# Chunked scan: seven levels of masked matmuls, four of them with stacked source rows read back through DRAM

**Profiler page.** How to read it: one execution, slowest core, us unless ns; L and a number is a source line. 1 busy time by engine, 2 the same in 40 slices (tenths; PEclk the granted TensorE clock), 3 DMA queues, 4 the chain that set the end, 5 groups by cost and what they waited for, 6 DMA issues and landing times. The chain is left out here.

```text
span 649.6 us, 8299 instructions
## 1 busy us (share of the span) xinstructions
PE 515.3 (79%) x2607; PEld 415.1 (64%) x2607; DVE 401.0 (62%) x961; ACT 237.8 (37%) x561; POOL 269.8 (42%) x273
## 2 busy tenths in 40 slices
PE   3966716999999999577899999949889976397750
PEld 2633315888888787455688888736679876297740
DVE  4539986989889998575443625076922335554537
ACT  2772600131221322235422343333047646144433
POOL 0005741678787777346233354031001001267743
PEclk9997857999999999868999999969969995599985
DMA  7000010000000000040000000060000010111222
GB/s 250 1 1 0 0 41 1 2 0 1 1 1 2 0 1 1 5 157 2 0 2 0 0 0 0 0 266 1 0 2 1 1 35 22 53 45 54 50 81 82
DMA packets 17430, 18.84 MB, mean 29 GB/s; under 512 B 4240, under 2 KB 14608, under 8 KB 17008
## 3 DMA queue, kind: packets, MB, share of 16 engines
q1 hardware_dynamic: 15920, 15.36, 7.2%
q0 software_dynamic: 1472, 3.02, 1.8%
HBM read 14.77 MB, written 3.60 MB: 28 GB/s over the span
## 5 line engine op out<-in xcount | busy, mean ns | idle before, releaser
L803 PE MATMUL terms_psum<-x_scaled,scores 128*128 128x256 f32 x512 | 115.9, 381 | 1.2 <-DVE terms L897 1.2
L803 PEld LDWEIGHTS terms_psum<-x_scaled,scores 128*128 128x128 f32 x512 | 95.6, 191 | 13.0 <-issue 1.4
L675 POOL TENSOR_TENSOR x_scaled<-x_heads,source_scale 128x512 f32<-128x512 f32 x62 | 66.9, 1109 | 9.0 <-PEq L138 9.0
L257 POOL TENSOR_TENSOR x_res<-x_res,layer_out 128x128 f32<-128x128 f32 x48 | 22.9, 506 | 108.4 <-ACT layer_out L250 108.1
L1053 PE MATMUL hidden_psum<-hidden_high,mlp_weights_high 128*128 128x512 f32 x128 | 51.9, 405 | 6.6 <-ACT gelu_out L1124 2.6
L1053 PE MATMUL hidden_psum<-hidden_low,mlp_weights_high 128*128 128x512 f32 x128 | 50.5, 395 | 0.0
L1053 PE MATMUL hidden_psum<-hidden_high,mlp_weights_low 128*128 128x512 f32 x128 | 50.4, 394 | 0.0
L870 DVE TENSOR_TENSOR terms<-terms_psum,target_scale 128x768 f32<-128x768 f32 (+1 forms) x32 | 34.7, 1085 | 19.0 <-PE terms_psum L808 19.0
L666 POOL TENSOR_TENSOR terms<-terms 128x768 f32<-128x768 f32 x15 | 27.2, 1816 | 45.4 <-DVE terms L870 45.4
L675 DVE TENSOR_TENSOR x_scaled<-x_heads,scale_psum 128x512 f32<-128x512 f32 x75 | 46.0, 679 | 0.0
L1850 ACT ACTIVATE expert_hidden<-slot_up_psum,slot_vecs 128x128 f32<-128x128 f32 x92 | 26.2, 368 | 45.1 <-PE slot_up_psum L1809 45.1
(11 more groups left out here) (297 smaller groups left out, 1201.9 us busy)
## 6 DMA issues: line engine op xcount, KB each, us to landing
expert_w<-in_ew1T SPq DMA_DIRECT2D x1, 2048.0 KB, 7.9
expert_w<-in_ew2T SPq DMA_DIRECT2D x1, 2048.0 KB, 13.2
x_res<-in_L_attn_x SPq DMA_DIRECT2D x4, 256.0 KB, 3.8
level_mask<-in_level_masks SPq DMA_DIRECT2D x1, 1024.0 KB, 10.3
mlp_late_weights<-in_h1T SPq DMA_DIRECT2D x1, 1024.0 KB, 5.5
mlp_late_weights<-in_h2T SPq DMA_DIRECT2D x1, 1024.0 KB, 8.9
rows<-payload SPq DMA_DIRECT2D x2, 512.0 KB, 3.2
layer_out<-routed SPq DMA_DIRECT2D x4, 256.0 KB, 3.7
```

What stands on the lines that cost most here:

```text
L257: self.nc.gpsimd.tensor_tensor(self.x[:, c, :], self.x[:, c, :], self.ao[:, c, :], ALU.add).then_inc(self.sem("x_added"), 1)
L675: return engine.tensor_tensor(heads(xs[:, k, level, :]), heads(p.xb[:, c, :]), e, ALU.mult)
L803: nc.tensor.matmul(p_terms[:, l, :], gm[:, k, j, r, :], xs[:, k, j, r * DI:(r + 1) * DI], start=(n == 0), stop=(n == len(parts) - 1))
```

**Old kernel.**

- median of 3 runs: 650.49 us (648.04 to 652.35)
- the profiled execution: 652.45 us, of which 649.6 us in the span of the profile
- scan, first to last matmul into `terms_psum`: 106.1 to 265.3 us
- busy over the whole span: PE, DVE, ACT, POOL: 79%, 62%, 37%, 42%
- load of `w_out` (128 KB), issue to landing: 2.1 us
- loads of x (256 KB each), issue to landing: 3.8 us

**Task.**

```python
xg = (lam * dt)[..., None, None] * xh
xb = ((1.0 - lam) * dt * alpha)[..., None, None] * x_prev
...
cum = jnp.cumsum(ch(log_dA), axis=2)
dmat = jnp.exp(jnp.where(mask[None, None, :, :, None], diff, NEG))
sg = jnp.einsum('bclgn,bcmgrn->bclmgr', Cc, Bgc) * SCALE
sb = jnp.einsum('bclgn,bcmgrn->bclmgr', Cc, Bbc) * SCALE
y_intra = jnp.einsum('bclmgr,bclmge,bcmgerp->bclgep', sg, dg, xgc) + jnp.einsum('bclmgr,bclmge,bcmgerp->bclgep', sb, dg, xbc)
...
def step(S, inp):
    cd, s = inp
    return (cd[..., None, None] * S + s, S)
...
y_inter = SCALE * jnp.einsum('bclgn,bclge,bcgenp->bclgep', Cc, dec_in, Sprev)
y = (y_intra + y_inter).reshape(B, T, D_INNER)
y = _rms(y * jax.nn.silu(z))
return y @ W_out
```

**Change tried.** Levels 0 to 2 and the diagonal stay as they were, with one matmul for each r. For levels 3 to 6 the 64 source rows of r = 0 and the 64 of r = 1 are stacked to 128 rows, so that one matmul does a level. To bring rows to other partitions, x is written to DRAM once while it is projected (`x_kept`, 16 stores of 256 KB), the unmasked score pair of each chunk is copied from PSUM by ScalarE and stored from ScalarE's queue (`scores_kept`), and SyncE's queue loads, for each chunk, four blocks of stacked x rows and four of stacked score rows. The scores are computed two chunks ahead. VectorE now masks three levels from the copied pair (`flat_scores`), four stacked levels from the loaded rows (`scores`), and the diagonal from PSUM (`own_scores`); it scales one flat level and the four stacked levels, while GpSimd scales four full copies, as before. The source scales of the stacked levels are computed for stacked rows ahead of the scan, with four more matmuls.

```diff
...
+STACK = 4
+FLAT = LEV - STACK
...
-            p.gmask = p.sb(m, "level_mask", [P, LEV + 1, R, P])
+            p.gmask = p.sb(m, "level_mask", [P, STACK, P])
+            p.fmask = p.sb(m, "flat_mask", [P, FLAT, R, P])
+            p.x_kept = nc.dram_tensor("x_kept", (NT, R, P, DI), F32, kind="Internal").ap()
+            p.scores_kept = nc.dram_tensor("scores_kept", (NT, R, P, P), F32, kind="Internal").ap()
...
+            for c in range(NT):
+                p.after(sp, "proj_out", c)
+                sp.dma_start(p.x_kept[c].rearrange("r s d -> s r d"),
+                             p.xb[:, c, :].rearrange("p (r d) -> p r d", r=R)).then_inc(p.sem("x_kept"), 16)
...
-            step(nc.vector.tensor_tensor(flat(w), p_next[:], flat(p.es[:, 0, :, :]), ALU.add))
+            nc.vector.tensor_tensor(flat(w), p_next[:], flat(p.es[:, 0, :, :]), ALU.add).then_inc(S("w_ready"), 1)
+            v.wait_ge(S("w_ready"), 1)
 
             def weighed(first, end):
                 for n in range(first, end):
                     v.wait_ge(S("exp_out"), n + 1)
-                    step(nc.vector.tensor_tensor(sums[n][0], sums[n][0], w, ALU.mult))
+                    if n == 2 * LEV or n < LEV + FLAT:
+                        step(nc.vector.tensor_tensor(sums[n][0], sums[n][0], w, ALU.mult))
+                    else:
+                        v.wait_ge(S("w_spread"), n - LEV - FLAT + 1)
+                        step(nc.vector.tensor_tensor(flat(sums[n][0]), flat(sums[n][0]), w_bank(n - LEV - FLAT)[:], ALU.mult))
 
...
 BY_DVE = 5
-FIRST_BY_DVE = 7
+EARLY = 2
 
...
-        bct = p.sb(s, "bc_turned", [N, 3, R + 1, P])
-        gm = p.sb(s, "scores", [P, 2, LEV + 1, R, P])
-        xs = p.sb(s, "x_scaled", [P, 2, LEV + 2, R * DI])
+        bct = p.sb(s, "bc_turned", [N, EARLY + 2, R + 1, P])
+        pairs = p.sb(s, "pair_scores", [P, 2, R, P])
+        own = p.sb(s, "own_scores", [P, EARLY + 1, R, P])
+        sources_in = p.sb(s, "level_scores_in", [P, 2, STACK, P])
+        gm = p.sb(s, "scores", [P, 2, STACK, P])
+        flat_gm = p.sb(s, "flat_scores", [P, 2, FLAT, R, P])
+        xk = p.sb(s, "x_levels", [P, 2, STACK, DI])
+        xs = p.sb(s, "x_scaled", [P, 2, STACK, DI])
+        flat_xs = p.sb(s, "flat_x_scaled", [P, 2, FLAT, R * DI])
+        x_own = p.sb(s, "x_own_scaled", [P, 2, R * DI])
+        x_end = p.sb(s, "x_end_scaled", [P, 2, R * DI])
         state = p.sb(s, "state", [N, 2, DI])
...
 
-        def scale(engine, c, k, level, e):
+        def scale(engine, dst, c, e):
             heads = lambda ap: ap.rearrange("p (r h q) -> p r h q", r=R, q=HD)
             e = e.unsqueeze(1).unsqueeze(3).to_broadcast([P, R, H, HD])
-            return engine.tensor_tensor(heads(xs[:, k, level, :]), heads(p.xb[:, c, :]), e, ALU.mult)
+            return engine.tensor_tensor(heads(dst), heads(p.xb[:, c, :]), e, ALU.mult)
+
+        def scale_stacked(engine, k, e):
+            heads = lambda ap: ap.rearrange("p l (h q) -> p l h q", q=HD)
+            e = e.unsqueeze(3).to_broadcast([P, STACK, H, HD])
+            return engine.tensor_tensor(heads(xs[:, k, :, :]), heads(xk[:, k, :, :]), e, ALU.mult)
+
+        def stacked(rows, level):
+            return rows.rearrange("r s d -> (r s) d").rearrange("(a f i) d -> a f i d", f=2, i=1 << level)[:, 0, :, :]
+
 
         @block.sync
         def _(sp):
+
+            def x_in(c):
+                if c >= 2:
+                    p.after(sp, "b_scaled_dve", c - 2)
+                for level in range(FLAT, LEV):
+                    p.load(sp, f"b_x_in{c % 2}", xk[:, c % 2, level - FLAT, :], stacked(p.x_kept[c], level))
+
+            def scores_in(c):
+                sp.wait_ge(S(f"b_pairs_kept{c % 2}"), 16 * (c // 2 + 1))
+                if c >= 2:
+                    p.after(sp, "b_masked", c - 2)
+                for level in range(FLAT, LEV):
+                    p.load(sp, f"b_scores_in{c % 2}", sources_in[:, c % 2, level - FLAT, :], stacked(p.scores_kept[c], level))
+
+            sp.wait_ge(S("x_kept"), 16 * NT)
+            x_in(0)
+            scores_in(0)
+            x_in(1)
+            scores_in(1)
...
         def _(a):
-            p.lead(a, "b_scales_out", "b_turned_out", "c_squared", "c_turned_out", "c_out")
+            p.lead(a, "b_scales_out", "b_turned_out", "b_pairs", "c_squared", "c_turned_out", "c_out")
 
             def scales_out(c):
...
 
-            turned(0)
-            turned(1)
+            def pairs_kept(c):
+
+                p.after(a, "b_scores", c)
+                if c >= EARLY:
+                    p.after(a, "b_state_summed", c - EARLY)
+                if c >= 2:
+                    a.wait_ge(S(f"b_pairs_kept{c % 2}"), 16 * (c // 2))
+                    p.after(a, "b_masked", c - 2)
+                nc.scalar.activation(pairs[:, c % 2, :, :].rearrange("p r t -> p (r t)"), pg, ACT.Copy).then_inc(S("b_pairs"), 1)
+                p.after(a, "b_pairs", c)
+                p.load(a, f"b_pairs_kept{c % 2}", p.scores_kept[c].rearrange("r s t -> s r t"), pairs[:, c % 2, :, :])
+
+            for c in range(EARLY):
+                turned(c)
+                pairs_kept(c)
+            turned(EARLY)
...
@@ -762,17 +857,21 @@
             def scores(c):
                 p.after(t, "b_turned_out", c)
 
-                p.after(t, "b_masked", c - 1)
-                p.after(t, "b_state", c - 1)
+                p.after(t, "b_own", c - 1)
+                if c >= EARLY:
+                    p.after(t, "b_state", c - EARLY)
+                j = c % (EARLY + 2)
                 for r in range(R):
-                    ins = nc.tensor.matmul(pg[:, r * P:(r + 1) * P], bct[:, c % 3, r, :], bct[:, c % 3, R, :], start=True, stop=True)
+                    ins = nc.tensor.matmul(pg[:, r * P:(r + 1) * P], bct[:, j, r, :], bct[:, j, R, :], start=True, stop=True)
                 ins.then_inc(S("b_scores"), 1)
 
             def state_sum(c, k):
-                p.after(t, "b_scaled_dve", c)
+                p.after(t, "b_state", c)
+                p.after(t, "b_own", min(c + EARLY, NT) - 1)
+                p.after(t, "b_scaled_end", c)
                 for r in range(R):
                     ins = nc.tensor.matmul(p_st, p.bcr[:, c, r * N:(r + 1) * N],
-                                           xs[:, k, LEV + 1, r * DI:(r + 1) * DI], start=(r == 0), stop=(r == R - 1))
+                                           x_end[:, k, r * DI:(r + 1) * DI], start=(r == 0), stop=(r == R - 1))
                 ins.then_inc(S("b_state_summed"), 1)
...
                         p.after(t, "b_terms_out", 2 * c - 1)
-                    parts = [(j, r) for j in ((0, 1) if l == 0 else (l + 1,)) for r in range(R)]
-                    for n, (j, r) in enumerate(parts):
-                        nc.tensor.matmul(p_terms[:, l, :], gm[:, k, j, r, :], xs[:, k, j, r * DI:(r + 1) * DI],
-                                         start=(n == 0), stop=(n == len(parts) - 1))
+                    if l == 0:
+                        for r in range(R):
+                            nc.tensor.matmul(p_terms[:, 0, :], own[:, c % (EARLY + 1), r, :], x_own[:, k, r * DI:(r + 1) * DI],
+                                             start=(r == 0), stop=False)
+                    if l < FLAT:
+                        for r in range(R):
+                            nc.tensor.matmul(p_terms[:, l, :], flat_gm[:, k, l, r, :], flat_xs[:, k, l, r * DI:(r + 1) * DI],
+                                             start=(l > 0 and r == 0), stop=(r == R - 1))
+                    else:
+                        nc.tensor.matmul(p_terms[:, l, :], gm[:, k, l - FLAT, :], xs[:, k, l - FLAT, :], start=True, stop=True)
                     if l == LEV // 2 and c >= 2:
                         y_multiply(c - 2)
                 p.after(t, "b_state", c)
-                nc.tensor.matmul(p_terms[:, LEV, :], bct[:, c % 3, R, :], state[:, k, :], start=True, stop=True).then_inc(S("b_terms"), 1)
-
-            turn(0)
-            turn(1)
-            scores(0)
+                nc.tensor.matmul(p_terms[:, LEV, :], bct[:, c % (EARLY + 2), R, :], state[:, k, :], start=True, stop=True).then_inc(S("b_terms"), 1)
+
+            for c in range(EARLY):
+                turn(c)
+                scores(c)
+            turn(EARLY)
             t.wait_ge(S("w_out_in"), 16)
             for c in range(NT):
                 k = c % 2
+                if c < NT - EARLY:
+                    scores(c + EARLY)
                 if c < NT - 1:
-                    scores(c + 1)
                     state_sum(c, k)
...
             nc.vector.memset(state[:, 0, :], 0.0).then_inc(S("b_state"), 1)
 
             def masked(c, k):
 
-                p.after(v, "b_scores", c)
-                if c:
-                    p.after(v, "b_state_summed", c - 1)
+                v.wait_ge(S(f"b_scores_in{k}"), 16 * STACK * (c // 2 + 1))
 
                 p.after(v, "b_terms", c - 2)
```

(140 more changed lines are left out.)

**Forecast.** The prediction took GpSimd and VectorE, not TensorE, to bound the changed scan at about 9.0 us a chunk. From 650.5 us it took off 17 for the scan and added 1 for the start: 634 us, range 621 to 650.

**Outcome.** The kernel now needs 1.8% more time.

| | before | changed |
|---|---|---|
| median | 651.42 us (648.04 to 656.42, 4 runs) | 663.15 us (658.01 to 665.4, 4 runs) |
| ratio | | 1.0183 [1.0139, 1.0227] |
| span of the profile | 649.6 us | 662.8 us |
| first scaling per target to the last (`target_scale`) | 114.4 to 267.0 us: 152.6 | 125.2 to 279.3 us: 154.1 |
| one chunk in the steady stretch | 10.13 us | 10.0 to 10.1 us |

The kernel became slower by 1.8%. The span of the profile grew by 13.2 us. Of these, 10.8 are a later start: the first scaling of sums comes at 125.2 us instead of 114.4. Another 1.5 lie between the first and the last scaling, and 0.9 behind it. The steady stretch (150 to 200 us), although four matmuls a chunk are gone, is no faster.

What follows compares the result with a forecast made beforehand.

Steps and rivals of the forecast that it cites:

- TensorE: Scan, TensorE's work: four matmuls, eight records at 0.227 us each, go from every chunk, 1.8 us, leaving 8.3.
- Slowed masks: Scan, two masks reading only SBUF beside GpSimd's adds: 1.4 us more for VectorE, to 8.7, 0.8 for GpSimd, to 8.8.
- The DMAs are hidden: Scan, score store and loads: at 2 to 4 us per transfer they fit into a chunk, scores being stored two chunks ahead.
- One microsecond for the start: Scan start: chunk 0 waits for the round trip but loses four VectorE scalings; with four more matmuls ahead, 1 us added.
- The chunk: Scan, time per chunk: about 9.0 us with gaps instead of 10.1, 1.1 less, 17 us over the scan.
- The way to the other side: Scan: late loads or ScalarE's queue make chunks 10.7 us, kernel 661; chance of over 1% slower 0.09.

**Why the prediction was wrong.**

**The outcome and its main cause.** The forecast was 634 us, 17 less than before; measured were 663.15, about 12 more. The change took four of 16 matmuls a chunk off TensorE, but gave the masks of VectorE two operands in SBUF, and those run beside GpSimd's sums. In this form the two engines shut each other out for whole instructions, and that took back what the matmuls had freed. With one mask operand in PSUM instead (score values left out, same shapes, and `w_out` loaded first) the kernel took 644.25 us against 658.1 without it, and the scan from first to last scaling of sums 141.1 us against 153.9. What made the kernel slower than before, rather than equal, is the start of the scan: the first scaling of sums came at 125.2 us instead of 114.4.

**TensorE, right in kind, a little short.** Four matmuls less were to leave 8.3 us of work a chunk, by 0.227 us for each record that goes. TensorE fell from 50.0 to 43.2 busy us in 50 and was no longer the bound, as forecast. But that is 8.6 us a chunk: the records that were left kept it busy for 0.251 us each, at a granted clock of 0.97 and 0.93 in the two halves of the stretch measured (before 1.00). In the kernel freed of the other causes, at full clock, it had 8.7 to 8.8. What makes up this difference was not taken apart.

**Slowed masks, right in kind, too small for VectorE.** The prediction gave 1.4 us more for the two masks, 2.9 in all, and 0.8 more for GpSimd. (Its totals, 8.7 us for VectorE and 8.8 for GpSimd, are 0.1 above its own terms.) GpSimd's two slowed sums took 0.9 us more (1.81 for 1.27, 1.09 for 0.73), as forecast. The masks took 3.5 us, and ahead of them stood a wait of 0.7 for the scores. When rows of x were loaded in their place, with no store to wait for, that wait went and the masks took 4.15 us, 2.5 over their 1.65 alone, with VectorE busy in 49.5 of 50 us. The failed step is that the price was read as a slower rate, from rows of both engines scaling side by side (1.28 and 1.49 us each), and multiplied by the masks' own length. It is a wait, and its length is that of the other engine's instruction: a mask of 0.96 us that starts with a sum of 1.81 waits for the sum, the next of 0.69 waits for the second sum of 1.27. The Trainium skill, "SBUF — State Buffer", section "Who interferes with whom", states this rule: `tensor_tensor` with both inputs in SBUF contends with GpSimd's reads, and the one that comes second is blocked until the first is done. The trace agrees: in the changed kernel the sum that started at 189.68 us, behind a mask that ended at 190.42, ended at 191.55, and the mask behind it at 192.09. In the kernel before, with its mask of 2048 elements merely read from SBUF, the mask took 3.92 us instead of 2.28, the sum behind it 3.20 instead of 1.27, and the kernel 659.05 us against 650.23.

**The DMAs are hidden, wrong.** The prediction let the store of the scores and the four loads fit into a chunk, at 2 to 4 us each by the large loads of before. From the copy of the scores at 186.8 us to the mask that used them at 198.1 it took 11.3: 0.4 for the copy, 4.7 until the store had landed, 2.3 to issue the four loads and 4.0 more until they had landed. In the steady stretch this cost little as long as the masks were slow (with no store to wait for, first to last scaling moved from 153.9 to 153.2 us), since VectorE would else have waited for GpSimd; with fast masks it cost 3.7 us (141.1 to 137.4).

**One microsecond for the start, wrong, and this is what decided the sign.** The prediction weighed chunk 0 alone. It passed over two things that the diff shows. The load of `w_out`, which TensorE awaits before its first chunk, now stood behind sixteen loads in SyncE's queue: TensorE stood idle for 17.2 us until it landed at 114.3. And VectorE masks chunk 1 before it scales the sums of chunk 0, so that the first scaling waits for the loads of two chunks. With the `w_out` load moved to the front, the first scaling came at 118.7 us instead of 125.2 and the kernel took 658.1 us. Of the 4.3 us that stayed, 2.1 went when rows of x were loaded with no store to wait for; even so chunk 1's loads were there only at 112.3 us.

**The chunk.** Forecast 9.0 us, measured 10.0 to 10.1 in the steady stretch, hardly better than the 10.13 before. With all three causes taken away (`w_out` first, no round trip, PSUM operand) a chunk took mostly 8.75 to 8.86 us and the kernel, its score values left out, 637.94, so the forecast time was about that of a kernel without them. What holds that last kernel there was read from the trace and not tried: TensorE is then busy nearly all the time, and the eight loads a chunk, whose issue fills 8.0 of 8.8 us, close a loop of 8.85.

**The way to the other side.** The prediction's one road to a slower kernel was loads that land too late, 10.7 us a chunk and 661 us. That time is near the 663.15 measured, but by luck: the loads did come late, by 0.7 us a chunk, yet a chunk stayed at 10.0 to 10.1, and the time was lost at the start.

**What to carry to other kernels.**

Before moving an operand of a VectorE instruction from PSUM to SBUF, look at what GpSimd does at that time: with both operands in SBUF each waits out the other's whole instruction, so add what is left of the other's duration, not a share of your own. When loads with waits are put into a queue, look for what else stands behind them, above all a load that another engine awaits at the start of a stage. A wait that ends last by the trace can be a mere cover: taking it away gives little if another one of the same length lies under it.

**What the runs showed of the hardware.**

- A VectorE multiply of 128x768 with both operands in SBUF took 0.96 us with GpSimd idle and up to 2.59 beside its sums; with one operand in PSUM it took 0.96 beside the same sums.
- A load of 128 rows of 512 B or 1 KB held SyncE's queue for 0.54 us at the median in the changed kernel, four of them for 2.3. In the fastest kernel four of them took 3.6 to 4.2 us to issue.
- Copying 128x256 scores from PSUM, storing them to DRAM and loading them back in four pieces took 11.3 us from the start of the copy to the mask that uses them, in a stretch where the DMA engines were 31% busy.
